# Whitening kernel: the tile stage in half rows, 112 tiles of 1568 pixels in 16 slots instead of 56 of 3136 in 8

## The chip, the cores and the metric

One core of a Trainium2 chip runs the whole program; the other cores are idle. The metric is device time in microseconds (us), the median of the runs. The engines are PE (TensorE, matrix products), ACT (ScalarE), DVE (VectorE), POOL (GpSimd) and SP (SyncE, which here only issues transfers). All large transfers go through the one queue that SP feeds, and 16 DMA engines work on it.

## The reference

The input x is 32 images of 256 channels with 56 x 56 pixels, float32 (103 MB). The channels form 16 groups of 16. Over all images and pixels, each group's covariance is computed, shrunk and factored, and the group is whitened with the inverse factor. A small gate (two matrices, a batch norm, clips) works on each image's channel means and gives one number per image and channel, which is added.

```python
xn = x - mean(x, axis=(0, 2, 3))
T = transpose(xn, (1, 0, 2, 3)).reshape(G, gs, -1)          # 16 groups of 16 channels
f_cov = einsum('gin,gjn->gij', T, T) / N
L = cholesky((1.0 - EPS) * f_cov + EPS * eye)
dec = einsum('gij,gjn->gin', inv(L), T)                      # whitened
x = transpose(dec.reshape(C, B, H, W), (1, 0, 2, 3))
y = mean(x, axis=(2, 3))
y = relu6(einsum('rc,bc->br', w_guide, y))
y = einsum('cr,br->bc', w_fuse, y)
y = relu6((y - bn_mean) * rsqrt(bn_var + BN_EPS) * bn_gamma + bn_beta)
out = x + y[:, :, None, None]
```

## The kernel before

x is read twice, in two stages, with a short serial part between.

**Moments, 0 to about 270 us.** Groups of 16 channels come in chunks (`load_chunk`, L330; transfers of 392 KB in rows of 784 pixels, 3136 B). ACT and DVE split them into float16 parts, PE sums their products. The last two groups (32 channels) stay in `chunks` on the chip ("kept"); they come in shorter rows (L354).

**Between, to about 292 us.** Totals, factorisation, the gate: small work on DVE, PE and ACT. During it the first eight tiles are loaded into `tiles`, which was PE's operand in the first stage and comes free part by part (`kept_summed`, `parts_of`).

**Tiles.** The other 224 channels are read again as `T` = 56 tiles of 128 rows by `HW` = 3136 pixels (a row is 12544 B, a tile 1568 KB). The first `TA` = 32 tiles are the first 128 channels of an image; the other 24 take 32 channels of four images. They use `TS` = 8 slots of `tiles`, a tile n in slot n % 8. For each tile, PE multiplies the tile's weights with `PIECES` = 7 pieces of `PW` = 448 pixels (L859; each float32 product is two passes) into `TB` = 4 banks of PSUM. ACT takes the even pieces (L478) and DVE the odd ones (L734): they add the bias and write back into the same slot. Then SP stores the tile (L362) and reloads the slot (L359). SP works in program order: the store of tile n+1, a wait for the store of tile n to have landed, the load of tile n+8. Tile 0 alone is stored in three parts (`FIRST`). After tiles 0 and 1 PE and DVE do some small work for the kept channels (`spread_mixed` and `spread_kept_weights`; `spread_kept_bias` and `take_kept_bias`).

From tile `QUAD0` = 4 on, one "quad" of the kept channels goes between two tiles, 49 in all: PE turns it (L879), ACT copies it (L488), PE whitens it (L892), DVE adds the bias (L741). When all quads are done, SP stores the kept channels in eight transfers (L393, rows of 3136 B), and then the last three tiles.

Of the kernel before, what the change touches and what calls it, by code (L numbers as in the profile page):

```python
# [25 lines left out]
P = 128  # L26
GS = 16
# [5 lines left out]
def whiten_and_gate(nc, x, w_guide, w_fuse, bn_gamma, bn_beta, bn_mean, bn_var, out):  # L33
    B, C, H, W_ = x.shape
# [27 lines left out]
    PAIR = 2 * GS  # L62
    TYPES = REST // PAIR
    TB_ALL = B * REST // P
    T = TA + TB_ALL
    TS = 8
    PIECES = 7
    PW = HW // PIECES
    FIRST = [0, 3, 5, PIECES]
    TB = 4  # L70
    QUAD0 = 4
    PX = 8
# [1 line left out]
    QUADS = J // QP  # L74
    PS = J // PX

    assert B * Q == P and J * Q == HW and JB * JW == J and 2 * GS * JW == P and PW * PIECES == HW
    assert HALVES == 2 and JB % 4 == 0 and T % TS == 0 and PAIR * Q == P and TYPES * PAIR == REST
    assert XS * CH * J == TS * HW and JB * P == TS * HW and PX * GS == P and QUADS * 2 == PS and QUAD0 + QUADS < T

    x_pix = x.rearrange("b c h w -> b c (h w)")
    out_pix = out.rearrange("b c h w -> b c (h w)")
# [2 lines left out]

    def kind_of(n):

        return 0 if n < TA else 1 + (n - TA) % TYPES

    def channels_of(dram, n):  # L90

        if n < TA:
            return dram[n, 0:P, :]
        t, u = (n - TA) % TYPES, (n - TA) // TYPES
        return dram[u * Q:(u + 1) * Q, P + t * PAIR:P + (t + 1) * PAIR, :].rearrange("b c f -> c b f")

    with ExitStack() as ctx:
        def sb(name, shape, dt=F32):
            return ctx.enter_context(nc.sbuf_tensor(name, shape, dt))
# [9 lines left out]
        kept_kw = chunks[:, :].rearrange("p (g c k w) -> p g c k w", g=HALVES, c=GS, w=JW)  # L109

        kept_spots = chunks[:, :].rearrange("p (g m k) -> p g m k", g=HALVES, k=PS)
        tiles = sb("tiles", [P, TS * HW])
        parts = tiles[:, :].bitcast(F16).rearrange("p (s k m) -> p s k m", s=2, m=P)
        hi = [parts[:, s, :, 0:GS * JW].rearrange("p k (c w) -> p c k w", w=JW) for s in range(2)]
        lo = [parts[:, s, :, GS * JW:P].rearrange("p k (c w) -> p c k w", w=JW) for s in range(2)]
# [169 lines left out]
        def parts_of(slot):  # L285

            g, at = slot // (TS // HALVES), slot % (TS // HALVES)
            end = (at + 1) * JB // (TS // HALVES)
            return part_index(g, [e >= end for e in ENDS[g]].index(True))

        def accumulated(g, e):
# [20 lines left out]

        def tile_bias(n):

            if n < TA:
                return bias[:, 0, n:n + 1]
            return mixed_bias[:, (n - TA) % TYPES, (n - TA) // TYPES:(n - TA) // TYPES + 1]
# [8 lines left out]
        def _(sp):  # L326
# [32 lines left out]
                sp.dma_start(tile_at[:, n % TS, :], channels_of(x_pix, n)).then_inc(tile_landed[n % TS], 16)  # L359

            def store_pieces(n, k0, k1):
                sp.dma_start(channels_of(out_pix[:, :, k0 * PW:k1 * PW], n),  # L362
                             tile_at[:, n % TS, k0 * PW:k1 * PW]).then_inc(tile_stored[n % TS], 16)

            def store_tile(n):
# [18 lines left out]
                sp.wait_ge(tile_stored[n % TS], stored(n))  # L384
                load_tile(n + TS)

            KEPT_AFTER = QUAD0 + QUADS
            for n in range(T - TS + 1, KEPT_AFTER):
                store_tile(n)
            sp.wait_ge(quad_taken, QUADS * HALVES)  # L390
# [22 lines left out]
        def _(act):  # L413
# [55 lines left out]
            nc.scalar.activation(root, pivots, ACT.Sqrt).then_inc(root_ready, 1)  # L469

            def take_tile(n):
                if n == TA:
                    act.wait_ge(mixed_ready, 1)
                for k in range(PIECES):
                    piece = n * PIECES + k
                    if piece % 2 == 0:
                        act.wait_ge(piece_ready, piece + 1)
                        nc.scalar.activation(tile_at[:, n % TS, k * PW:(k + 1) * PW], ps[:, piece % TB, 0:PW],  # L478
                                             ACT.Identity, bias=tile_bias(n)).then_inc(act_taken, 1)

            def copy_quad(j):

                act.wait_ge(quad_turned, j + 1)
                if j == 0:
                    act.wait_ge(mixed_ready, 1)
                if j >= 2:
                    act.wait_ge(quad_whitened, j - 1)
                nc.scalar.activation(turned[j % 2].rearrange("p n m -> p (n m)"), ps[:, TURN[j % 2], :],  # L488
                                     ACT.Copy).then_inc(quad_copied, 1)

            act.wait_ge(bias_ready, 1)
            for n in range(T):
                take_tile(n)
                if QUAD0 <= n < QUAD0 + QUADS:
                    copy_quad(n - QUAD0)

        @block.vector
        def _(dve):
# [248 lines left out]
            for n in range(T):  # L747
                take_tile(n)
                if n == 0:
                    spread_kept_weights()  # L750
                if n == 1:
                    take_kept_bias()
                if QUAD0 < n <= QUAD0 + QUADS:
                    take_quad(n - QUAD0 - 1)

        @block.tensor
        def _(pe):
# [115 lines left out]
            def turn_quad(j):  # L873

                if j >= 2:
                    pe.wait_ge(quad_copied, j - 1)
                for g in range(HALVES):
                    for n in range(2):
                        last = nc.tensor.transpose(ps[:, TURN[j % 2], (g * 2 + n) * P:(g * 2 + n + 1) * P],  # L879
                                                   kept_spots[:, g, :, j * 2 + n], ident[:, :])  # L880
                last.then_inc(quad_turned, 1)
# [15 lines left out]
            for n in range(T):  # L897
                whiten_tile(n)
                if n == 0:
                    spread_mixed()  # L900
                if n == 1:
                    spread_kept_bias()
                if QUAD0 <= n < QUAD0 + QUADS:
                    turn_quad(n - QUAD0)
                if QUAD0 < n <= QUAD0 + QUADS:
                    whiten_quad(n - QUAD0 - 1)


# [21 lines left out]
```

## Time and profile before

| | |
|---|---|
| median of 3 runs | 733.33 us (733.16 to 734.85) |
| profiled execution | 733.38 us, its span 731.6 us |
| PE, DVE, ACT busy | 572.9, 423.5, 384.3 us |
| moved by DMA | 295.99 MB, mean 405 GB/s |
| mean granted TensorE clock | 0.931 of full speed |

The span runs from the first to the last instruction of the profiled execution; what lies around it is 1.8 us. Busy times are means over stages with different limits, so a stage has to be read by itself. "Landing" is the moment when a transfer's semaphore tells that it is complete; "issue" is SP's instruction that starts it. A share of DMA above 1 means that packets of an engine overlap in the records.

### The profile page before, as it was taken

How to read it: one execution, taken by the hardware profiler on the slowest of the kernel's cores; microseconds unless marked ns; L12 is line 12 of the kernel's file. 1: busy time of each engine (PE TensorE's matmuls, PEld its weight loads, DVE VectorE, ACT ScalarE, POOL GpSimd, SP SyncE). 2: the span in 40 equal slices, each digit the busy share in tenths (PEclk: the TensorE clock that was granted, in tenths of full speed). 3: DMA queues.
4: the chain of work that ended last, by engine and by line, in shares of the span. 5: the costliest groups of instructions: out<-in, count | busy, mean ns of one | idle time of the engine just before them, and what ended most of it. 6: DMA issues, size and time to landing. Idle time of an engine off the chain costs nothing.

```text
span 731.6 us, 12167 instructions
## 1 busy us (share of the span) xinstructions
PE 572.9 (78%) x4599; PEld 416.7 (57%) x4599; DVE 423.5 (58%) x510; ACT 384.3 (53%) x868; POOL 0.7 (0%) x6
## 2 busy tenths in 40 slices
PE   0487687887688982999999999999999989998100
PEld 0486687887578972555666566656555555554000
DVE  5889989998989886444444444444444434443000
ACT  5888988988989960344344344444333333332000
POOL 0000000000000000000000000000000000000000
PEclk9998999999989995899999999999999999999655
DMA  8999999999999998599999999999999999999997
GB/s 329 410 407 408 410 410 410 410 410 410 410 410 388 364 392 362 222 362 420 426 425 428 427 419 425 431 427 426 428 431 430 428 425 428 430 429 427 414 402 334
DMA packets 66158, 295.99 MB, mean 405 GB/s; under 512 B 8456, under 2 KB 18768, under 8 KB 51920
## 3 DMA queue, kind: packets, MB, share of 16 engines
q1 hardware_dynamic: 65760, 295.46, 99.2%
q8 instruction: 18, 0.29, 0.2%
q10 hardware_dynamic: 368, 0.14, 0.1%
q14 instruction: 12, 0.10, 0.0%
HBM read 192.81 MB, written 102.76 MB: 404 GB/s over the span
## 4 chain that ended last, share of the span: by engine, by line
PE 34%; DMA 25%; SPq 24%; DVE 4%; issue 4%; ACT 2%; ACTq 0%; DVEq 0%
PE ps L859 25%; DMA out_dram<-tiles 20%; SPq L330 19%; DMA chunks<-in_x_dram 4%; SPq L354 4%; PE ps L892 3%; PE ps L773 3%; PE ps L879 2%; DMA tiles<-in_x_dram 2%; DVE tiles L566 1%; ACT tiles L432 1%; ACT tiles L447 1%; DVE small L660 1%; SPq L359 1%; DVE small L658 0%
## 5 line engine op out<-in xcount | busy, mean ns | idle before, releaser
L773 PE MATMUL ps<-tiles 128*128 128x128 f16 x3136 | 193.5, 228 | 65.8 <-DVE tiles L566 63.1
L773 PEld LDWEIGHTS ps<-tiles 128*128 128x128 f16 x3136 | 190.9, 103 | 68.8 <-issue 66.4
L566 DVE TENSOR_TENSOR tiles<-chunks,tiles 128x3136 f16<-128x3136 f32 x56 | 191.6, 3423 | 21.7 <-ACT tiles L432 21.3
L432 ACT ACTIVATE tiles<-chunks 128x784 f16<-128x784 f32 x224 | 189.1, 845 | 26.3 <-DMA chunks<-in_x_dram 16.8
L859 PE MATMUL ps<-tiles,weights 128*128 128x448 f32 x448 | 175.8, 545 | 0.0
L859 PE MATMUL ps<-tiles,small 128*128 128x448 f32 x336 | 132.4, 546 | 15.3 <-DMA tiles<-in_x_dram 15.3
L478 ACT ACTIVATE tiles<-ps,bias 128x448 f32<-128x448 f32 x112 | 70.9, 633 | 122.3 <-PE ps L859 122.3
L859 PEld LDWEIGHTS ps<-tiles,weights 128*128 128x128 f32 x448 | 83.8, 192 | 73.4 <-issue 73.1
L734 DVE TENSOR_SCALAR tiles<-ps,bias 128x448 f32<-128x448 f32 x112 | 76.6, 684 | 82.2 <-PE ps L859 82.2
L478 ACT ACTIVATE tiles<-ps,small 128x448 f32<-128x448 f32 x84 | 53.2, 633 | 106.4 <-PE ps L859 106.4
L734 DVE TENSOR_SCALAR tiles<-ps,small 128x448 f32<-128x448 f32 x84 | 57.5, 684 | 79.8 <-PE ps L859 79.8
L859 PEld LDWEIGHTS ps<-tiles,small 128*128 128x128 f32 x336 | 61.9, 190 | 73.4 <-issue 53.5
L741 DVE TENSOR_TENSOR chunks<-ps,kept_bias 128x256 f32<-128x256 f32 x98 | 37.1, 420 | 50.5 <-PE ps L892 50.5
L892 PE MATMUL ps<-spread_pixels,small 128*128 128x128 f32 x392 | 51.8, 275 | 0.0
L892 PEld LDWEIGHTS ps<-spread_pixels,small 128*128 128x128 f32 x392 | 48.2, 193 | 0.4 <-issue 0.4
L432 ACT ACTIVATION_READ_ACCUMULATOR tiles<-chunks x224 | 41.8, 187 | 0.0
L879 PEld LDWEIGHTS ps<-ident,chunks 128*128 128x128 f32 x196 | 30.7, 200 | 18.0 <-issue 18.0
L488 ACT ACTIVATE small<-ps 128x512 f32<-128x512 f32 x49 | 29.0, 593 | 13.9 <-PE ps L879 13.9
L447 ACT ACTIVATE tiles<-chunks 128x392 f16<-128x392 f32 (+3 forms) x80 | 34.6, 433 | 1.4 <-DMA chunks<-in_x_dram 0.7
L575 DVE TENSOR_TENSOR tiles<-chunks,tiles 128x1568 f16<-128x1568 f32 (+4 forms) x24 | 29.4, 1244 | 4.9 <-ACT tiles L447 4.8
L879 PE MATMUL ps<-ident,chunks 128*128 128x128 f32 x196 | 30.7, 279 | 0.0
L447 ACT ACTIVATION_READ_ACCUMULATOR tiles<-chunks 128x1 f32 x80 | 14.9, 186 | 0.0
(107 smaller groups left out, 61.7 us busy)
## 6 DMA issues: line engine op xcount, KB each, us to landing
chunks<-in_x_dram SPq DMA_DIRECT2D x240, 392.0 KB, 11.6
tiles<-in_x_dram SPq DMA_DIRECT2D x56, 1568.0 KB, 11.2
out_dram<-tiles SPq DMA_DIRECT2D x55, 1568.0 KB, 14.5
out_dram<-chunks SPq DMA_DIRECT2D x8, 1568.0 KB, 21.2
chunks<-in_x_dram SPq DMA_DIRECT2D x8, 304.0 KB, 8.0
chunks<-in_x_dram SPq DMA_DIRECT2D x4, 480.0 KB, 8.0
chunks<-in_x_dram SPq DMA_DIRECT2D x4, 288.0 KB, 6.1
out_dram<-tiles SPq DMA_DIRECT2D x2, 448.0 KB, 2.6
```

The costliest lines, as they stand in the source:

```text
L330: sp.dma_start(chunk_at[q:P:Q, slot, u * LO_C:(u + 1) * LO_C], x_quarter[q][:, bass.ds(first_channel + u * LO_C, LO_C), :]).then_inc(x_lan ...
L432: nc.scalar.activation(hi[s][:, c], chunk_kw[:, slot, c % CH], ACT.Identity, accum_out=sums[:, bass.ds(i * (2 * GS) + (s * GS + c), 1)]).t ...
L447: nc.scalar.activation(hi[g][:, c, k0:k1], kept_kw[:, g, c, k0:k1], ACT.Identity, accum_out=accumulated(g, e)[:, c:c + 1]).then_inc(hi_rea ...
L478: nc.scalar.activation(tile_at[:, n % TS, k * PW:(k + 1) * PW], ps[:, piece % TB, 0:PW], ACT.Identity, bias=tile_bias(n)).then_inc(act_tak ...
L566: nc.vector.tensor_tensor(lo[s][:, c:c + LO_C], chunk_kw[:, slot, u * LO_C:(u + 1) * LO_C], hi[s][:, c:c + LO_C], ALU.subtract).then_inc(l ...
L575: nc.vector.tensor_tensor(lo[g][:, c:c + LO_C, k0:k1], kept_kw[:, g, c:c + LO_C, k0:k1], hi[g][:, c:c + LO_C, k0:k1], ALU.subtract).then_i ...
L734: nc.vector.tensor_scalar(tile_at[:, n % TS, k * PW:(k + 1) * PW], ps[:, piece % TB, 0:PW], tile_bias(n), None, ALU.add).then_inc(dve_take ...
L741: nc.vector.tensor_tensor(kept_spots[:, g, :, j * 2:(j + 1) * 2].rearrange("p (c w) n -> p c w n", w=PX), ps[:, WHITE[j % 2], g * 2 * P:(g ...
L773: last = nc.tensor.matmul(cov[s], parts[:, s, k, :], parts[:, s, k, :], start=(k == 0), stop=(k == JB - 1))
L859: nc.tensor.matmul(ps[:, piece % TB, 0:PW], tile_weights[kind_of(n)], tile_at[:, n % TS, k * PW:(k + 1) * PW], start=True, stop=True).then ...
L879: last = nc.tensor.transpose(ps[:, TURN[j % 2], (g * 2 + n) * P:(g * 2 + n + 1) * P], kept_spots[:, g, :, j * 2 + n], ident[:, :])
L892: last = nc.tensor.matmul(ps[:, WHITE[j % 2], (g * 2 + n) * P:(g * 2 + n + 1) * P], turned[j % 2][:, g * 2 + n, :], spread_pixels[:, g, :] ...
```

## The change

The tiles are cut in half along their pixels (`ROWS` = 2). There are 112 half tiles of 128 rows by `HWR` = 1568 pixels (6272 B a row, 784 KB) in 16 slots of half the size, so `tiles` takes the same space. A half tile has 4 pieces of 392 pixels, in place of 3.5 of 448. Each wait, store and reload in SP's program now stands for half a tile. Half tile 0 is stored in two parts of two pieces. The work after "tile 0" and "tile 1" now follows half tiles 0 and 1; a quad follows the second half of each tile. `parts_of` rounds up, since the 16 slots don't end on whole parts.

```diff
-    T = TA + TB_ALL
-    TS = 8
-    PIECES = 7
-    PW = HW // PIECES
-    FIRST = [0, 3, 5, PIECES]
+    ROWS = 2
+    HWR = HW // ROWS
+    T = (TA + TB_ALL) * ROWS
+    TS = 8 * ROWS
+    PIECES = 4
+    PW = HWR // PIECES
+    FIRST = [0, 2, PIECES]
...
     def kind_of(n):
 
+        n = n // ROWS
         return 0 if n < TA else 1 + (n - TA) % TYPES
 
-    def channels_of(dram, n):
-
+    def channels_of(dram, n, k0=0, k1=PIECES):
+
+        f0 = n % ROWS * HWR
+        n = n // ROWS
+        cols = dram[:, :, f0 + k0 * PW:f0 + k1 * PW]
         if n < TA:
-            return dram[n, 0:P, :]
+            return cols[n, 0:P, :]
         t, u = (n - TA) % TYPES, (n - TA) // TYPES
-        return dram[u * Q:(u + 1) * Q, P + t * PAIR:P + (t + 1) * PAIR, :].rearrange("b c f -> c b f")
+        return cols[u * Q:(u + 1) * Q, P + t * PAIR:P + (t + 1) * PAIR, :].rearrange("b c f -> c b f")
...
-        tiles = sb("tiles", [P, TS * HW])
+        tiles = sb("tiles", [P, TS * HWR])
...
-            end = (at + 1) * JB // (TS // HALVES)
+            end = -(-(at + 1) * JB // (TS // HALVES))
...
             def store_pieces(n, k0, k1):
-                sp.dma_start(channels_of(out_pix[:, :, k0 * PW:k1 * PW], n),
+                sp.dma_start(channels_of(out_pix, n, k0, k1),
                              tile_at[:, n % TS, k0 * PW:k1 * PW]).then_inc(tile_stored[n % TS], 16)
...
-            KEPT_AFTER = QUAD0 + QUADS
+            KEPT_AFTER = (QUAD0 + QUADS) * ROWS
...
-                if QUAD0 <= n < QUAD0 + QUADS:
-                    turn_quad(n - QUAD0)
-                if QUAD0 < n <= QUAD0 + QUADS:
-                    whiten_quad(n - QUAD0 - 1)
+                if n % ROWS == 1 and QUAD0 <= n // ROWS < QUAD0 + QUADS:
+                    turn_quad(n // ROWS - QUAD0)
+                if n % ROWS == 1 and QUAD0 < n // ROWS <= QUAD0 + QUADS:
+                    whiten_quad(n // ROWS - QUAD0 - 1)
```

In SP's program, at the start of the tile stage, loads (`tiles<-in_x_dram`) and stores (`out_dram<-tiles`) with rows x elements stood like this before, with what each waits for:

```order
L359 DMA tiles<-in_x_dram 128x3136 [waits kept_summed] x8
L362 DMA out_dram<-tiles 128x1344 [waits dve_taken,act_taken]
L362 DMA out_dram<-tiles 128x896 [waits dve_taken,act_taken] x2
L359 DMA tiles<-in_x_dram 128x3136 [waits tile_stored0]
L362 DMA out_dram<-tiles 128x3136 [waits dve_taken,act_taken] x2
L359 DMA tiles<-in_x_dram 128x3136 [waits tile_stored1]
```

And at the same place now:

```order
L366 DMA tiles<-in_x_dram 128x1568 [waits kept_summed] x16
L369 DMA out_dram<-tiles 128x784 [waits dve_taken,act_taken] x2
L366 DMA tiles<-in_x_dram 128x1568 [waits tile_stored0]
L369 DMA out_dram<-tiles 128x1568 [waits dve_taken,act_taken] x2
L366 DMA tiles<-in_x_dram 128x1568 [waits tile_stored1]
```

The order of kinds is the same, but each row stands for half the bytes, and the first store needs 784 pixels of each row where it needed 1344.

On DVE, the small work after the first tile (`small` and `spread_pixels` written from `ident`, `ps` and `bias`) stood here before, between the evictions (`tiles<-ps,bias`):

```order
L734 TENSOR_SCALAR tiles<-ps,bias 128x448 x3
L699 COPY small<-bias 128x128
L701 COPY small<-ident 128x384
L704 TENSOR_TENSOR spread_pixels<-ps,same_pixel 128x256
L707 TENSOR_TENSOR small<-ps,small 128x96
L711 TENSOR_TENSOR small<-small,same_lane 128x384
L734 TENSOR_SCALAR tiles<-ps,bias 128x448 x4
```

And now:

```order
L741 TENSOR_SCALAR tiles<-ps,bias 128x392 x2
L706 COPY small<-bias 128x128
L708 COPY small<-ident 128x384
L711 TENSOR_TENSOR spread_pixels<-ps,same_pixel 128x256
L714 TENSOR_TENSOR small<-ps,small 128x96
L718 TENSOR_TENSOR small<-small,same_lane 128x384
L741 TENSOR_SCALAR tiles<-ps,bias 128x392 x2
```

The five instructions now stand after DVE's two pieces of half tile 0, that is in the middle of the old tile 0.

## Rows read from the trace of the kernel before

**Rows 1.** The page, part 2: DMA share in tenths and GB/s, 40 slices.
```profile
span 731.6 us, 12167 instructions
...
DMA  8999999999999998599999999999999999999997
GB/s 329 410 407 408 410 410 410 410 410 410 410 410 388 364 392 362 222 362 420 426 425 428 427 419 425 431 427 426 428 431 430 428 425 428 430 429 427 414 402 334
```

**Rows 2.** Windows: stretch, length, busy of each engine, PEclk, DMA share, GB/s.
```profile
60.00:200.00 140.00, 108.33 (x1764) 106.81 (x1764) 125.59 (x55) 123.57 (x285) 0.00 (x0) 0.93 1.03 410
268.00:284.00 16.00, 5.40 (x90) 4.62 (x87) 14.65 (x53) 1.24 (x8) 0.00 (x0) 0.76 1.01 428
289.00:298.00 9.00, 8.40 (x22) 5.12 (x22) 2.02 (x8) 1.27 (x2) 0.00 (x0) 0.57 0.10 39
298.00:304.00 6.00, 6.00 (x19) 3.09 (x18) 4.13 (x9) 2.04 (x4) 0.00 (x0) 1.00 0.67 268
304.00:314.00 10.00, 10.00 (x34) 5.50 (x33) 4.71 (x9) 3.88 (x7) 0.00 (x0) 1.00 0.88 341
314.00:340.00 26.00, 26.00 (x90) 14.74 (x89) 11.77 (x19) 11.34 (x19) 0.00 (x0) 1.00 1.00 390
340.00:500.00 160.00, 160.00 (x628) 97.12 (x627) 76.27 (x133) 66.45 (x110) 0.00 (x0) 1.00 1.01 426
500.00:660.00 160.00, 147.95 (x566) 88.58 (x565) 67.94 (x119) 59.68 (x98) 0.00 (x0) 1.00 1.01 428
686.00:712.00 26.00, 0.00 (x0) 0.00 (x0) 0.00 (x0) 0.00 (x0) 0.00 (x0) 0.50 1.03 403
714.00:726.00 12.00, 0.00 (x0) 0.00 (x0) 0.00 (x0) 0.00 (x0) 0.00 (x0) 0.50 1.03 430
```

**Rows 3.** The chain that ended last, in order of time: start, us, what.
```profile
306.89 15.87 PE ps L859 x42
...
329.84 5.26 PE ps L859 x14
335.57 0.89 PE ps L892 x8
336.46 5.26 PE ps L859 x14
...
511.74 14.26 DMA out_dram<-tiles
526.66 14.28 DMA out_dram<-tiles
```

**Rows 4.** SP's waits: us in total, times, longest us.
```profile
SPq L359 <- DMA out_dram<-tiles: 282.5, 48, 7.3
```

**Rows 5.** SP in order of time: start, us, transfers (first the hole, then later).
```profile
297.75 3.34 SPq L362 DMA_DIRECT2D out_dram<-tiles  x3
303.27 0.34 SPq L359 DMA_DIRECT2D tiles<-in_x_dram  x1
306.87 6.39 SPq L362 DMA_DIRECT2D out_dram<-tiles  x2
...
518.55 0.55 SPq L359 DMA_DIRECT2D tiles<-in_x_dram  x1
519.20 0.75 SPq L362 DMA_DIRECT2D out_dram<-tiles  x1
526.02 0.55 SPq L359 DMA_DIRECT2D tiles<-in_x_dram  x1
```

**Rows 6.** The page, part 5: evictions on DVE; busy us, mean ns, idle before.
```profile
L734 DVE TENSOR_SCALAR tiles<-ps,bias 128x448 f32<-128x448 f32 x112 | 76.6, 684 | 82.2 <-PE ps L859 82.2
...
L741 DVE TENSOR_TENSOR chunks<-ps,kept_bias 128x256 f32<-128x256 f32 x98 | 37.1, 420 | 50.5 <-PE ps L892 50.5
```

**Rows 7.** PE's first tile and DVE beside it, in order of time.
```profile
292.37 7.69 PE L859 MATMUL ps<-tiles,weights 128*128 128x448 f32 x14
...
295.84 0.68 DVE L734 TENSOR_SCALAR tiles<-ps,bias 128x448 f32<-128x448 f32 x1 [2.87 <-PE ps L859]
...
299.95 0.22 DVE L699 COPY small<-bias 128x128 f32<-128x128 f32 x1
...
301.28 0.56 DVE L711 TENSOR_TENSOR small<-small,same_lane 128x384 f32<-128x384 f32 x1
```

**Rows 8.** The page, part 6: transfers, count, KB each, median us from issue to landing.
```profile
chunks<-in_x_dram SPq DMA_DIRECT2D x240, 392.0 KB, 11.6
...
out_dram<-tiles SPq DMA_DIRECT2D x2, 448.0 KB, 2.6
```

More of the change, by code:

```diff
@@ L75, in whiten_and_gate @@
     PS = J // PX
-    assert B * Q == P and J * Q == HW and JB * JW == J and 2 * GS * JW == P and PW * PIECES == HW
+    assert B * Q == P and J * Q == HW and JB * JW == J and 2 * GS * JW == P and PW * PIECES == HWR
     assert HALVES == 2 and JB % 4 == 0 and T % TS == 0 and PAIR * Q == P and TYPES * PAIR == REST
-    assert XS * CH * J == TS * HW and JB * P == TS * HW and PX * GS == P and QUADS * 2 == PS and QUAD0 + QUADS < T
+    assert XS * CH * J == TS * HWR and JB * P == TS * HWR and PX * GS == P and QUADS * 2 == PS and (QUAD0 + QUADS) * ROWS < T
     x_pix = x.rearrange("b c h w -> b c (h w)")
@@ L313, in tile_bias @@
         def tile_bias(n):
+            n = n // ROWS
             if n < TA:
@@ L471, in take_tile @@
             def take_tile(n):
-                if n == TA:
+                if n == TA * ROWS:
                     act.wait_ge(mixed_ready, 1)
@@ L493, in _ @@
                 take_tile(n)
-                if QUAD0 <= n < QUAD0 + QUADS:
-                    copy_quad(n - QUAD0)
+                if n % ROWS == 1 and QUAD0 <= n // ROWS < QUAD0 + QUADS:
+                    copy_quad(n // ROWS - QUAD0)
         @block.vector
@@ L752, in _ @@
                     take_kept_bias()
-                if QUAD0 < n <= QUAD0 + QUADS:
-                    take_quad(n - QUAD0 - 1)
+                if n % ROWS == 1 and QUAD0 < n // ROWS <= QUAD0 + QUADS:
+                    take_quad(n // ROWS - QUAD0 - 1)
         @block.tensor
@@ L902, in _ @@
                     spread_kept_bias()
-                if QUAD0 <= n < QUAD0 + QUADS:
-                    turn_quad(n - QUAD0)
-                if QUAD0 < n <= QUAD0 + QUADS:
-                    whiten_quad(n - QUAD0 - 1)
+                if n % ROWS == 1 and QUAD0 <= n // ROWS < QUAD0 + QUADS:
+                    turn_quad(n // ROWS - QUAD0)
+                if n % ROWS == 1 and QUAD0 < n // ROWS <= QUAD0 + QUADS:
+                    whiten_quad(n // ROWS - QUAD0 - 1)
 _INS = ['x', 'L1_conv_w_guide', 'L1_conv_w_fuse', 'L1_conv_bn_gamma', 'L1_conv_bn_beta', 'L1_conv_bn_mean',
```

## Prediction, written before the result was known

> **What bounds the kernel now.** The page's two rows of DMA share and GB/s come first, because they show one resource busy from end to end: the share is 9 tenths in all but a few of the 40 slices, and the dent lies in slices 15 to 18 [rows 1]. The windows then give the level of each stretch [rows 2]. From 340 to 660 us the queue moves 426 and 428 GB/s at a share of 1.01, while PE goes from fully busy to partly idle without the rate changing. So the transfers set the pace, not an engine. The chain of waits says the same in order of time: until about 511 us it runs along PE, whose tile and quad take 5.26 and 0.89 us and some small gaps, 6.6 us a tile; from 511.74 us it is a store of 14.26 us every 14.9 us, two tiles' worth [rows 3]. PE had eight tiles loaded ahead, spends them at its faster pace, and then waits for loads. SP's own longest wait is for stores to finish, 282.5 us in 48 waits [rows 4]. The steady cycle is 7.46 us for one load and one store of 1568 KB (518.55 to 526.02, one load issue to the next; SP's two issues take 0.55 and about 0.75 us of it) [rows 5].
>
> Two things can therefore change the end: bytes per us while the queue is full, and the time in which it has nothing to move. The second is one hole. From 289 to 298 us the queue moves 39 GB/s, then 268, 341 and 390 up to 340 us [rows 2]. Against 428 that is 9 x 389/428 = 8.2 us, then 2.2, 2.0 and 2.3: together 14.8 us. The hole begins when the eight preloads have landed, and it ends when stores of whitened tiles can be issued and free slots for the next loads.
>
> **What doesn't matter.** PE streams the same columns: 7 pieces of 448 or 8 of 392 are both 3136, with two passes each. The 42 passes of 15.87 us are 0.38 us each [rows 3], so 0.33 us at 392 columns if time goes by columns, and 16 of them take 5.3 us again. The evictions get more numerous (224 in place of 196 on each of ACT and DVE). Even if the shorter ones cost as much as the long ones, DVE has 4 x 0.68 + 2 x 0.42 = 3.6 us of work per tile [rows 6], under the 7.46 us cycle: the cost is nothing as long as the transfers set the pace, and would appear at 7.5 us a tile. SP issues twice as many transfers: 4 issues, 2.6 us, in the same cycle [rows 5]. The preloads become 16 transfers; they have until 292.37 us, when PE takes the first tile [rows 7], and that instant hangs on the small matrix work, not on them. At the end, the eight kept stores stand between the same bytes as before, and the queue is full there (403, then 430 GB/s) [rows 2].
>
> **The rate of half rows (a loss).** A tile's transfer has 128 rows of 12544 B; now it will be two transfers with 128 rows of 6272 B. The trace has no such row but has both neighbours. Loads: rows of 3136 B (the chunks, 128 rows a transfer) run at 410 GB/s, rows of 12544 B (preloads) at 428 [rows 2]. For the 1.606 MB of a tile that is 3.916 and 3.751 us, 0.165 us for the three further rows that each long row is cut into; half rows add one, so 0.055 us. Stores: 3136 B rows (the kept stores, 686 to 712 us) at 403, 12544 B rows (714 to 726) at 430: 3.984 and 3.734 us, 0.083 us for one further row. I take cost by the count of rows because loads at both sizes have 128 rows over 16 DMA engines in a transfer, so that what a transfer costs by itself is in it too. After the hole 48 loads and 56 stores remain: 48 x 0.055 + 56 x 0.083 = 2.6 + 4.7 = **+7.3 us**. Bounds: nothing, if half rows run like whole ones; and 48 x 0.165 + 56 x 0.25 = 21.9 us, if they run like quarter rows.
>
> A rule speaks against this change more strongly. The Trainium skill (DMA: Bandwidth & Descriptors, sections Bandwidth and Anatomy of one DMA) asks for transfers of at least 1 MiB, and puts about 2.0 us fixed beside the bytes; a half tile is 784 KB. If that were paid in line, its sum would be 104 x 2.0 = 208 us more. Rows of this case disagree: 392 KB transfers follow each other at 410 GB/s, one per 0.98 us, though each takes 11.6 us from issue to landing [rows 2, 8]. The fixed part is hidden while others are queued; where they aren't is the last rival below.
>
> **The hole (a gain).** The fixed part of a lone transfer: the two 448 KB stores land 2.6 us after issue, 1.07 us of it bytes at 428 GB/s, so 1.5 us; I put 0.85 before the first byte and 0.65 behind the last (a choice).
> - First store. Now it waits for three pieces of 448 columns and is issued at 297.75 us [rows 5]; it will wait for two of 392. DVE began to evict the second piece at 295.84, 3.47 us after PE started [rows 7]. In this stretch the granted clock is at its low level (0.57 on average over 289 to 298) [rows 2], so the columns count: x 392/448 gives 295.4, and 0.68 us later the store can go, at 296.1. First byte at 296.95, done at 297.9.
> - Second part of that half tile: pieces 2 and 3, ready at about 298.4, bytes 299.25 to 300.2, landed at 300.9.
> - First reload: issued at 303.27 now [rows 5], as all of tile 0 must be stored. It will go at 300.9, bytes from 301.8 to 303.7.
> - Second half tile: DVE has the spread work of 1.9 us (299.95 to 301.84 now) [rows 7], which moves ahead of its pieces. So they are done at about 301.6, and their store joins the queue behind the reload, until 305.6.
> - Third half tile: ready at 305.1, its bytes at 305.95, a gap of 0.35 us. PE then gives a half tile per 2.7 us, faster than the 3.75 us of a half store and half load, so no later gap follows. In the kernel as it is, tile 2's store is issued 6 us after tile 1's of 306.87, with the queue empty between [rows 5].
>
> The stretches without work sum to 7.05 (289.9 to 296.95) + 1.35 + 1.6 + 0.35 = 10.35 us. The same count on the times of now, from the issues in [rows 5], gives 8.7 (to 297.75 + 0.85), 0.4 between the parts of tile 0, 1.5 around the reload at 303.27, and 2.2 ahead of tile 2's store (the reload's and tile 1's bytes end at 311.6; the store is issued at the end of its row, near 312.9): 12.8. The other 2.0 us of the 14.8 are lower rates while the queue is short (298 to 340 us). Carried over wholly, the new hole is 12.35 (gain 2.4 us); not at all, 10.35 (gain 4.4 us). The queue will be short for about 10 us (297 to 307) in place of 42, so I carry 10/42 of it, 0.5 us: **-3.9 us**.
>
> **Sum.** The profiled execution took 733.38 us beside its span of 731.6 us, and the median of the runs is 733.33, the same for this purpose. 733.38 + 7.3 - 3.9 = **736.8 us**. With the gain at its two ends 736.3 to 738.3.
>
> **Rivals.**
> - *Faster: half rows move like whole ones.* Then only the hole remains: 733.4 - 3.9 = 729.5. For it: a long row could be moved in pieces inside the engine anyway. Against it: 410 against 428 and 403 against 430, from one queue [rows 2]. It decides the sign once a further row costs less than half of what I take (3.9 us in all). 0.10.
> - *They cancel.* The quarter rows may be slow for a reason that halves share only in part (they start at other addresses; the kept stores take 512 rows in a transfer). At half the price, 3.6 us, and with the gain at 3.9 to 4.4: 732.6 to 733.1. 0.24.
> - *Half rows run like quarter rows.* 733.4 + 21.9 - 3.9 = 751.4. Nothing but the lack of a row speaks for it. 0.03.
> - *The queue runs dry.* SP issues a load only when the store of that slot has landed. At that moment the queue holds one load and one store, 7.5 us of work now and 3.8 us then. It decides when landing notice, issue and first byte (0.65 + 0.55 + 0.85, some 2.1 us) exceed the 3.8. The rate of 314 to 340 us, 390 GB/s, kept up over the 180 MB that remain (104 x 1.606 and 12.8 of kept stores), would cost 180/0.390 - 180/0.427 = 40 us: about 770. The margin of 1.7 us is against it. 0.03, the chance that small transfers pay their fixed part included.
>
> **How the numbers follow.** The forecast has 0.60, its own range 735.6 to 738.9. The chances of the rivals are 0.10, 0.24, 0.03 and 0.03. Within 0.3% (2.2 us, about what a measurement of this kernel tells from no change) is 731.2 to 735.5. So faster is 0.10, same 0.24, slower 0.66. The range takes in the cancelling case with 1 us below it and, above the 738.3, 2 us for a dearer row: 731.5 to 740.5; the first, third and fourth rivals lie outside.
>
> **What would show it.** Right: 418 to 422 GB/s in the stretches that now have 426 and 428, at the same DMA share; a load issue every 3.8 us; the first store issued near 296 us and the first reload near 301; a hole of about 11 us by the same count; PE waiting for loads in the last third. Wrong: 426 or more in the steady stretch (the first rival), about 410 (the third), or a share under 1.0 there (the fourth); a DVE or ACT that is late, seen as stores waiting for evictions in the steady stretch; a reload that does not move ahead of 303.

## The result: 809.77 us, 10.3% slower

The changed kernel took 809.77 us (median of 4 runs, 807.73 to 811.63) beside 733.25 us for the kernel before (4 runs, 731.74 to 734.85). The ratio is 1.1031, with a 95% interval of 1.101 to 1.1052. The prediction, 736.8 us with a range to 740.5, missed it by 73 us.

### The profile after

The page, part 2, of the changed kernel (DMA share in tenths and GB/s, 40 slices), against [rows 1]:

```profile
span 806.8 us, 12673 instructions
...
DMA  9999999999999959999999999999999999999998
GB/s 342 409 406 410 410 410 410 410 410 410 410 382 326 423 229 368 397 343 357 359 338 344 342 348 362 355 343 346 345 351 352 359 322 333 340 349 359 418 402 347
```

The share looks as full as before, with the dent no deeper. Only the line below shows the loss: from slice 17 to slice 36 (counted from 0) it reads 322 to 362 GB/s, where it read 419 to 431 before from slice 18 on. The windows, in the columns of [rows 2], give it by stretch (the last two lie in the kept stores and the last tiles, where 686 to 726 us lay before):

```profile
268.00:284.00 16.00, 5.43 (x91) 4.65 (x88) 14.66 (x53) 1.24 (x8) 0.00 (x0) 0.75 1.02 423
289.00:298.00 9.00, 8.40 (x26) 5.47 (x26) 2.43 (x9) 1.17 (x2) 0.00 (x0) 0.58 0.34 137
298.00:304.00 6.00, 6.00 (x24) 3.88 (x25) 3.97 (x12) 2.11 (x4) 0.00 (x0) 1.00 0.59 172
304.00:314.00 10.00, 10.00 (x32) 5.72 (x31) 4.85 (x8) 4.34 (x8) 0.00 (x0) 1.00 0.96 329
314.00:340.00 26.00, 26.00 (x99) 16.41 (x98) 12.30 (x22) 12.02 (x21) 0.00 (x0) 1.00 1.02 422
340.00:500.00 160.00, 146.75 (x603) 95.29 (x602) 69.72 (x128) 63.11 (x108) 0.00 (x0) 0.98 0.99 347
500.00:660.00 160.00, 125.55 (x489) 77.52 (x487) 56.94 (x106) 51.51 (x88) 0.00 (x0) 0.97 0.97 345
760.00:785.00 25.00, 0.00 (x0) 0.00 (x0) 0.00 (x0) 0.00 (x0) 0.00 (x0) 0.50 1.03 402
790.00:802.00 12.00, 0.00 (x0) 0.00 (x0) 0.00 (x0) 0.00 (x0) 0.00 (x0) 0.50 1.02 420
```

Where SP issues transfers without waiting for landings, half rows run as forecast: 423 as preloads, 420 at the end. From 314 to 340 us they still reach 422, and from 340 to 660 us it is 347 and 345, though in both stretches each load goes out at the landing of a store, with the same work queued behind it. SP's loads in order of time show where the loss sets in:

```profile
315.10 0.34 SPq L366 DMA_DIRECT2D tiles<-in_x_dram  x1
318.91 0.34 SPq L366 DMA_DIRECT2D tiles<-in_x_dram  x1
...
330.49 0.34 SPq L366 DMA_DIRECT2D tiles<-in_x_dram  x1
334.32 0.34 SPq L366 DMA_DIRECT2D tiles<-in_x_dram  x1
339.34 0.34 SPq L366 DMA_DIRECT2D tiles<-in_x_dram  x1
```

Up to 334.32 us five distances in a row are 3.81 to 3.90 us, as forecast; the next is 5.02. PE, full until 500 us before, now idles from 340 us on: it waits for loads.

The chain that ended last, in order of time (start, us, what), shows what took PE's place:

```profile
422.54 5.27 PE ps L866 x16
432.99 8.64 DMA out_dram<-tiles
441.64 7.03 DMA tiles<-in_x_dram
451.06 8.77 DMA out_dram<-tiles
```

Until about 430 us the chain runs along PE as in [rows 3]. Then a store and a load issued at its landing follow each other: 432.99 + 8.64 = 441.63, the landing of the store, and at 441.64 the load goes out. SP's waits for stores grew from the 282.5 us of [rows 4]:

```profile
SPq L366 <- DMA out_dram<-tiles: 327.7, 96, 6.3
```

SP in order of time (start, us, transfers), first the hole and then the steady stretch, against [rows 5]:

```profile
296.18 2.25 SPq L369 DMA_DIRECT2D out_dram<-tiles  x2
300.48 0.34 SPq L366 DMA_DIRECT2D tiles<-in_x_dram  x1
301.48 3.86 SPq L369 DMA_DIRECT2D out_dram<-tiles  x2
307.73 0.34 SPq L366 DMA_DIRECT2D tiles<-in_x_dram  x1
...
441.64 0.34 SPq L366 DMA_DIRECT2D tiles<-in_x_dram  x1
...
445.43 0.34 SPq L366 DMA_DIRECT2D tiles<-in_x_dram  x1
...
450.62 0.34 SPq L366 DMA_DIRECT2D tiles<-in_x_dram  x1
...
454.40 0.34 SPq L366 DMA_DIRECT2D tiles<-in_x_dram  x1
...
459.85 0.34 SPq L366 DMA_DIRECT2D tiles<-in_x_dram  x1
```

The loads go out 3.79, 5.19, 3.78 and 5.45 us apart. Every second distance is the forecast 3.8 us; the other is 1.4 to 1.7 us too long. The same 15 us in 40 slices of 0.375 us (DMA share in tenths, GB/s):

```profile
DMA  9989999976799999898999989899999997388996
GB/s 435 435 368 468 435 435 435 335 134 151 167 251 251 318 301 251 318 418 368 468 385 435 445 368 468 368 435 385 418 468 418 452 218 151 117 268 318 318 284 217
```

So the queue isn't evenly slower. It runs at some 420 GB/s, and every 9 us falls for about 3.4 us (443.0 to 446.4, then from 452.0) to between 117 and 318. The share stays at 6 to 9 tenths meanwhile, but for one slice of 3 in the second fall: rows are under way, only slowly. From the landings in the trace, the load of 441.64 landed 3.25 us after the transfer ahead of it, where the others follow by 1.9; the loads of 450.62 and 459.85 took 3.5 and 3.8 us. Stores stay at 1.9.

The evictions of the page, part 5, answer to [rows 6]; those of part 6 (KB each, median us from issue to landing) to [rows 8]:

```profile
L741 DVE TENSOR_SCALAR tiles<-ps,bias 128x392 f32<-128x392 f32 x128 | 80.1, 626 | 111.7 <-PE ps L866 111.7
...
tiles<-in_x_dram SPq DMA_DIRECT2D x112, 784.0 KB, 7.3
...
out_dram<-tiles SPq DMA_DIRECT2D x2, 392.0 KB, 2.4
```

The evictions are off the path: DVE idles before them for PE.

### The profile page after: what moved, and what is told of

It reads as the page before. It is cut to its first block, busy times and chain, and to the rows that moved or that the text cites. A ratio compares the mean times of both kernels' runs of the same rounds, so it can differ in the third digit from the quotient of the medians.

```text
span 806.8 us, 12673 instructions
## 1 busy us (share of the span) xinstructions
PE 595.6 (74%) x4711; PEld 443.4 (55%) x4711; DVE 429.4 (53%) x538; ACT 393.7 (49%) x896; POOL 0.7 (0%) x6
## 4 chain that ended last, share of the span: by engine, by line
DMA 37%; PE 29%; SPq 14%; DVE 5%; issue 4%; ACT 3%; ACTq 0%; DVEq 0%
PE ps L866 20%; DMA out_dram<-tiles 19%; DMA tiles<-in_x_dram 14%; SPq L337 11%; PE ps L780 6%; DMA chunks<-in_x_dram 4%; SPq L361 3%; DVE tiles L573 3%; PE ps L899 2%; ACT tiles L439 2%; PE ps L886 1%; ACT tiles L454 1%; DVE small L667 1%; ACT tiles L485 0%; DVE small L665 0%
## 5 line engine op out<-in xcount | busy, mean ns | idle before, releaser
L780 PE MATMUL ps<-tiles 128*128 128x128 f16 x3136 | 195.5, 229 | 63.7 <-DVE tiles L573 60.7
L780 PEld LDWEIGHTS ps<-tiles 128*128 128x128 f16 x3136 | 192.9, 104 | 66.7 <-issue 64.5
L866 PE MATMUL ps<-tiles,weights 128*128 128x392 f32 x512 | 181.7, 507 | 18.6 <-DMA tiles<-in_x_dram 18.6
L866 PE MATMUL ps<-tiles,small 128*128 128x392 f32 x384 | 149.8, 538 | 47.6 <-DMA tiles<-in_x_dram 47.1
L866 PEld LDWEIGHTS ps<-tiles,weights 128*128 128x128 f32 x512 | 96.7, 195 | 87.8 <-DMA tiles<-in_x_dram 24.9
L485 ACT ACTIVATE tiles<-ps,bias 128x392 f32<-128x392 f32 x128 | 75.1, 587 | 134.3 <-PE ps L866 134.3
L741 DVE TENSOR_SCALAR tiles<-ps,bias 128x392 f32<-128x392 f32 x128 | 80.1, 626 | 111.7 <-PE ps L866 111.7
L866 PEld LDWEIGHTS ps<-tiles,small 128*128 128x128 f32 x384 | 74.6, 204 | 109.3 <-DMA tiles<-in_x_dram 63.5
L741 DVE TENSOR_SCALAR tiles<-ps,small 128x392 f32<-128x392 f32 x96 | 60.1, 626 | 131.1 <-PE ps L866 131.1
L485 ACT ACTIVATE tiles<-ps,small 128x392 f32<-128x392 f32 x96 | 56.4, 587 | 141.5 <-PE ps L866 141.5
L454 ACT ACTIVATION_READ_ACCUMULATOR tiles<-chunks 128x1 f32 x80 | 14.8, 186 | 0.0
```

Of the source, the lines that this page charges most:

```text
L454: nc.scalar.activation(hi[g][:, c, k0:k1], kept_kw[:, g, c, k0:k1], ACT.Identity, accum_out=accumulated(g, e)[:, c:c + 1]).then_inc(hi_rea ...
L741: nc.vector.tensor_scalar(tile_at[:, n % TS, k * PW:(k + 1) * PW], ps[:, piece % TB, 0:PW], tile_bias(n), None, ALU.add).then_inc(dve_take ...
L780: last = nc.tensor.matmul(cov[s], parts[:, s, k, :], parts[:, s, k, :], start=(k == 0), stop=(k == JB - 1))
L866: nc.tensor.matmul(ps[:, piece % TB, 0:PW], tile_weights[kind_of(n)], tile_at[:, n % TS, k * PW:(k + 1) * PW], start=True, stop=True).then ...
```

## The experiments

They vary either the rows and transfers or what stands in the queue. "Behind" means: transfers already issued and queued behind the store that SP waits for. In the kernel before this is a load and a store of 1568 KB, 7.5 us; in the changed kernel a load and a store of 784 KB, 3.8 us. The theory is that 3.8 us behind are too few; the rivals are something in the half rows themselves (their start, their length, the transfers' size).

**Three stores ahead, from half tile 24.** SP issues the store of n+3, not n+1, before it waits for that of n.

```diff
+            LAG, RAMP = 3, 24
+            issued = [2]
             for n in range(1, T - TS):
-                store_tile(n + 1)
+                while issued[0] <= n + (1 if n < RAMP else LAG):
+                    store_tile(issued[0])
+                    issued[0] += 1
                 sp.wait_ge(tile_stored[n % TS], stored(n))
                 load_tile(n + TS)
...
```

> The changed kernel, with the stores of half tiles issued three ahead of the awaited one instead of one (from half tile 24 on), so that the queue holds about as many bytes at each wait as before the change. Theory A (the halved queue leaves too few bytes behind the store that is waited for, and the engines stall at the change from one transfer to the next): the steady stretch goes from 347 to about 420 GB/s and the run to 735 to 745 us. Theory B (a second half of a row, which begins at byte 6272, no multiple of 256, makes its load slow: every second load takes 3.3 to 3.9 us, the others 1.9): nothing changes, 805 to 815 us, 340 to 350 GB/s.

It took 757.58 us (one run; the kernel before 733.63), more than the 735 to 745 expected, since the first 24 half tiles keep the short queue. Its DMA row from 400 to 440 us (a slice is 1 us) and its steady window:

```profile
GB/s 408 347 226 226 295 345 395 408 276 358 408 295 201 295 232 376 420 408 427 439 427 408 430 414 427 408 427 433 427 420 427 420 427 427 414 433 433 427 401 433
```

```profile
500.00:660.00 160.00, 143.03 (x583) 89.59 (x582) 67.85 (x125) 61.04 (x104) 0.00 (x0) 1.00 1.02 423
```

The same half transfers change from one behaviour to the other within a microsecond, at about 416 us, when the stores ahead have reached the queue. This points at the queue and not at the rows.

**Rows cut at multiples of 256 B.** The halves have 1600 and 1536 pixels, 6400 and 6144 B, so that every row starts at a multiple of 256 B.

```diff
+    CUT = 1600
...
+    def width(n):
+
+        return (CUT if n % ROWS == 0 else HW - CUT) // PIECES
...
-        f0 = n % ROWS * HWR
+        f0, pw = n % ROWS * CUT, width(n)
...
```

> The changed kernel, with each row cut after 1600 pixels (6400 B, a multiple of 256 in the row and in the slot) instead of 1568; pieces of 400 and 384 pixels. Theory A (too few bytes queued): nothing changes, 805 to 815 us. Theory B (the start of the second half): the slow loads vanish, the steady stretch goes to about 420 GB/s and the run to 732 to 742 us.

```profile
340.00:500.00 160.00, 144.26 (x588) 92.91 (x587) 68.18 (x127) 61.91 (x105) 0.00 (x0) 0.99 0.98 350
```

813.75 us (one run), 350 GB/s: the start of the rows is not the cause. The Trainium skill (DMA: Bandwidth & Descriptors, How a descriptor splits into AXI transactions) says that a read that doesn't start at a multiple of 256 B fetches bytes it can't use; this run does not show that it matters here.

**Whole tiles, each transfer issued as two.** The kernel before, with loads and stores cut into two half-row transfers (`LOADS, STORES = 2, 2`), and with loads alone (`2, 1`). Waits, slots and bytes behind stay as they were.

```diff
-                sp.dma_start(tile_at[:, n % TS, :], channels_of(x_pix, n)).then_inc(tile_landed[n % TS], 16)
+                for c in range(LOADS):
+                    f0, f1 = c * HW // LOADS, (c + 1) * HW // LOADS
+                    sp.dma_start(tile_at[:, n % TS, f0:f1],
+                                 channels_of(x_pix[:, :, f0:f1], n)).then_inc(tile_landed[n % TS], 16)
...
```

> The kernel before, whole tiles, slots, pieces and waits as they were, but each load and each store of a whole tile issued as two transfers of half rows. The queue holds the same bytes at each wait as before. Theory A (too few bytes queued): only the price of the rows, about 741 us (7 to 8 us over 733), 420 GB/s. Theory B (the start of the second half): the loads of second halves are slow here too, 48 x 1.6 us, 805 to 820 us.

> As the run before with whole tiles, but only the loads are issued as two transfers of half rows; the stores stay whole. Theory A (too few bytes queued): about 737 us. Theory B, if it is the load alone that suffers from its start: about 810 us; if it takes a store of half rows beside it: about 737 us as well, and then the stores decide.

```profile
340.00:500.00 160.00, 159.67 (x627) 96.90 (x626) 75.60 (x132) 66.72 (x109) 0.00 (x0) 1.00 1.02 418
```

Both cut: 742.43 us, 8.8 more than the kernel before beside it; loads alone: 735.68, 2.05 more (one run each). The first has the changed kernel's transfers, twice as many of 784 KB, and runs at 418 GB/s. So the forecast's price of the half rows (2.6 for loads, 7.3 in all) is of the right size, as far as one run each can tell (17 runs of the kernel before lie between 732.42 and 736.88), and neither row length nor transfer size makes the loss.

**Whole rows, short queue.** The kernel before with rows uncut, but each transfer takes every other row of a tile, 64 rows; waits, stores and reloads go by such halves, one store ahead.

```diff
-            return dram[n, 0:P, :]
+            return dram[n, c:P:step, :]
...
+            for h in range(2, 2 * (T - TS)):
+                n, c = h // 2, h % 2
+                store_half((h + 1) // 2, (h + 1) % 2)
+                sp.wait_ge(half_stored[c][n % TS], half_count(n))
+                load_half(n + TS, c)
...
```

> The kernel before, rows of 12544 B uncut, but each whole tile moved as two transfers of every other row (64 rows each), with stores, waits and reloads in SP's order by such halves, one store ahead, as in the changed kernel. The queue then holds half the bytes at each wait, with no row cut. If the short queue alone is the cause: the steady stretch falls to 340 to 360 GB/s, 800 to 815 us. If it takes cut rows as well: about 426 GB/s and 731 to 738 us.

```profile
340.00:500.00 160.00, 143.25 (x538) 85.31 (x536) 64.80 (x114) 56.96 (x93) 0.00 (x0) 0.97 0.96 339
```

816.84 us (one run; 734.15 before), 339 GB/s: the loss without any half row.

**Two and three stores ahead from the start.** The first experiment's edit with LAG 2 and 3, RAMP 6.

> The changed kernel with stores issued two half tiles ahead of the awaited one from half tile 6 on: as many bytes in the queue at each wait as before the change (7.6 us of work), in half rows. If the bytes queued decide: 418 to 423 GB/s in the steady stretch, and 733.4 + 8.8 (the price of half rows in both directions, measured) - 2.4 (the smaller hole) = 740 us, 737 to 743. If it takes three ahead: 347 to 400 GB/s and above 755 us.

> As the run with two ahead, but three ahead from half tile 6 on. If two are enough, three bring nothing more: 737 to 743 us, within 2 us of it. If the queue needs more than before the change had, this is the faster one.

```profile
289.00:298.00 9.00, 8.41 (x26) 5.37 (x24) 2.37 (x8) 1.17 (x2) 0.00 (x0) 0.56 0.26 104
298.00:304.00 6.00, 6.00 (x25) 3.89 (x25) 4.14 (x12) 1.93 (x4) 0.00 (x0) 1.00 0.59 170
304.00:314.00 10.00, 10.00 (x32) 5.83 (x31) 4.67 (x8) 4.53 (x8) 0.00 (x0) 1.00 0.96 322
314.00:340.00 26.00, 26.00 (x98) 16.33 (x98) 12.47 (x22) 11.84 (x21) 0.00 (x0) 1.00 1.01 391
340.00:500.00 160.00, 160.00 (x676) 106.22 (x675) 78.63 (x145) 71.24 (x121) 0.00 (x0) 1.00 1.02 423
```

741.48 and 741.39 us; ratios to the kernel before 1.0099 (1.008 to 1.0117) and 1.01 (1.0082 to 1.0118). Two stores ahead put the 7.5 us back behind the awaited store, and 68 of the 76.5 us are gone. A third one adds nothing. What is left, some 7.3 us, is what the forecast asked for the rows alone, so no gain from the hole is to be seen in it (the first four lines are the hole's; they are counted further down).

**Half tiles in the hole, whole tiles after it.** The first eight half tiles as in the changed kernel, then pairs of half tiles in one transfer with whole rows.

```diff
+        EARLY = 8
...
+            for n in range(EARLY, T - TS, ROWS):
+                store_tile(n + ROWS, ROWS)
+                wait_stored(n)
+                load_tile(n + TS, ROWS)
...
```

> The changed kernel's tiles, pieces and slots, but only the first eight half tiles are stored, and their slots reloaded, as half rows; all other loads and stores move two neighbouring slots at once, whole rows of 12544 B in the order and depth of the kernel before. If the short queue and the rows are all that the change costs and the smaller hole all that it gains: 733.4 - 2.4 + about 0.6 = 731.6 us, 729.5 to 733. If the finer pieces or the changed order cost something of their own: 734 us or more.

734.21 us, ratio 0.9998 (0.9986 to 1.001): no gain, above the 729.5 to 733 expected. Its first store and reload go out early (296.04, 300.96), but the hole, counted as in the prediction, is 15.5 us where it was 14.8. No version tried beats the kernel before.

**How much must be behind.** Two kernels on one chip, both edited from (half) tile 6 on, `RAMP` = 6. In half tiles (`LAG` = 2): SP waits for the store of n, then issues the store of n+2 and the load of n+16, so that three half transfers are behind. In whole tiles: it waits for n, then stores n+1 and loads n+8, so that one whole transfer is behind.

```diff
...
-                store_tile(n + 1)
+                if n <= RAMP:
+                    store_tile(n + 1)
+                    issued[0] += 1
                 sp.wait_ge(tile_stored[n % TS], stored(n))
+                if n >= RAMP:
+                    store_tile(n + LAG)
+                    issued[0] += 1
                 load_tile(n + TS)
...
```

And in whole tiles:

```diff
...
-                store_tile(n + 1)
+                if n < RAMP:
+                    store_tile(n + 1)
                 sp.wait_ge(tile_stored[n % TS], stored(n))
+                if n >= RAMP:
+                    store_tile(n + 1)
                 load_tile(n + TS)
```

> Half tiles; from half tile 6 on SP waits for the store of half tile n, then issues the store of n+2 and the load of n+16. Behind the store that is waited for, three half transfers are queued (some 5.6 us of work), between the two of the changed kernel (3.8 us, 809.8) and the four of lag 2 (7.5 us, 741.5). If a gap of about 4.5 us has to be covered (notice, two issues, first byte, and the lag of the slowest engine), 5.6 us are enough: 740 to 744 us, 417 to 423 GB/s from 340 to 660 us. If the need is nearer to 7 us, the rate falls between: 760 to 790 us and 360 to 400 GB/s. I expect the first, 6 in 10.

> Whole tiles of the kernel before; from tile 6 on SP waits for the store of tile n, then issues the store of n+1 and the load of n+8. Behind the store that is waited for, one whole transfer is queued: 3.75 us of work, as many bytes as two half transfers, in the long rows. If the work queued counts, the loss of the changed kernel returns: 340 to 370 GB/s from 340 to 660 us, 795 to 830 us. If the number of transfers behind it counts, one is worse than two: over 830 us. If it is something that half transfers alone have, 733 to 745 us.

```profile
340.00:500.00 160.00, 160.00 (x678) 106.33 (x677) 78.56 (x146) 71.28 (x121) 0.00 (x0) 1.00 1.02 422
```

Three behind: 741.35 us (ratio 1.0109, 1.008 to 1.0138), 422 GB/s: 5.6 us are enough. One whole transfer: 762.00 us (1.0391, 1.0361 to 1.0421), 399 and 391 GB/s, which no theory had put there. 28.7 us over 42 waits are 0.7 us a wait; the changed kernel loses 68 us over its 96 waits, also 0.7 each. Halving the tile doubles the waits. That the price goes by the wait alone is not shown, since the two also differ in what is issued first.

**One half transfer behind.** The last edit, in half tiles: 1.9 us behind.

> Half tiles; from half tile 6 on SP waits for the store of half tile n, then issues the store of n+1 and the load of n+16. One half transfer (1.9 us of work) is queued behind the store that is waited for. In the changed kernel the loads were issued 3.8 and 5.2 to 5.8 us apart by turns: with two transfers behind, two waits are under way by turns, and the longer distance is the time that must be covered from the end of one store to the first bytes of what is issued upon it. Theory A, that this time is a fixed 4.4 (whole tiles, one behind) to 5.5 us: a cycle of 6.3 to 7.4 us for each half tile, 217 to 255 GB/s from 340 to 660 us. Theory B, that the time is 2.1 to 2.6 us as in a lone transfer, and the rest is the lag of one DMA engine behind the others, which goes away when the queue runs empty: a cycle of 4.0 to 4.5 us, 357 to 400 GB/s. I expect something between, nearer to B: 300 to 360 GB/s, 800 to 860 us.

821.31 us (1.1196, 1.1118 to 1.1273). SP in order of time, the stores that it issues at each landing:

```profile
441.10 0.33 SPq L369 DMA_DIRECT2D out_dram<-tiles  x1
...
445.18 0.33 SPq L369 DMA_DIRECT2D out_dram<-tiles  x1
...
449.27 0.33 SPq L369 DMA_DIRECT2D out_dram<-tiles  x1
...
455.57 0.33 SPq L369 DMA_DIRECT2D out_dram<-tiles  x1
...
459.67 0.33 SPq L369 DMA_DIRECT2D out_dram<-tiles  x1
```

Four of the first seven cycles are 4.08 to 4.10 us: 1.9 for the new store and 2.2 from the end of one store to the first bytes of the next. So the prediction's 2.1 us is right for these cycles. From the landings in the trace, they are the ones in which the 16 DMA engines end the awaited store within 0.25 to 0.45 us of each other. The other cycles are 4.5 to 6.3 us long and hold a slow load; in the longest, from 449.27, the engines end that load 2.75 us apart. With half the work behind, the rate is 346 and 338 GB/s, hardly under that of the changed kernel, and within what was expected between the two theories: neither a fixed turn of 4.4 us and more, nor the 2.2 us alone.

**A store first, at the depth of the changed kernel.** Three behind, but before it issues, SP also waits for the load behind the awaited store. Then a store and a load are left, 3.8 us, and what SP issues first is a store.

```diff
...
                 sp.wait_ge(tile_stored[n % TS], stored(n))
+                if n >= RAMP:
+                    sp.wait_ge(tile_landed[(n - LAG) % TS], landed(n + TS - LAG))
+                    store_tile(n + LAG)
+                    issued[0] += 1
                 load_tile(n + TS)
...
```

> The kernel with three half transfers behind the awaited store (741.4), with one wait more: before SP issues the store of half tile n+2 and the load of n+16, it also waits until the load of n+14 has landed, which is next in the queue behind the store of n. Then one store and one load (3.8 us) are left in the queue, as in the changed kernel, but what SP issues first at that moment is a store and not a load. In the kernel before, the first reload into the empty queue takes 6.9 us from issue to landing, 3.1 us more than its bytes, where a lone store takes 1.5 us more than its bytes. Theory A, that the price of the turn is that of a lone load (some 3.7 us with notice and issue, against 3.8), and a store's is 2.1: full rate, 415 to 423 GB/s from 340 to 660 us, 740 to 746 us. Theory B, that 3.8 us behind are too few whatever is issued first: 340 to 360 GB/s, 795 to 815 us. Whole tiles with one transfer of 3.75 us behind and the store issued first went at 399 and 391 GB/s, so something between is the likeliest: 380 to 420 GB/s, 741 to 775 us.

```profile
340.00:500.00 160.00, 151.96 (x632) 98.76 (x631) 73.31 (x135) 66.12 (x113) 0.00 (x0) 1.00 1.00 374
```

783.39 us (1.067, 1.0612 to 1.0729), 374 GB/s, above the range given as likeliest, and between theories A and B. Against 741.4 and 809.8: with a store first 26 of the 68 us come back, and 42 stay lost. So 3.8 us are too few even when a store goes first. That the 26 us come from what is issued first is not shown, since the last wait of this kernel is for a load's landing and not a store's.

The steady stretch of all of them:

| behind the awaited transfer | issued first | GB/s, 340 to 500 and to 660 us | us |
|---|---|---|---|
| load and store, whole: 7.5 us (before) | load | 426, 428 | 733.3 |
| four halves: 7.5 us | load | 423, 417 | 741.5 |
| three halves: 5.6 us | store | 422, 416 | 741.4 |
| one whole: 3.75 us | store | 399, 391 | 762.0 |
| two halves: 3.8 us | store | 374, 373 | 783.4 |
| two halves: 3.8 us (the change) | load | 347, 345 | 809.8 |
| two halves in whole rows: 3.75 us | load | 339, 345 | 816.8 |
| one half: 1.9 us | store | 346, 338 | 821.3 |

## Why the prediction was wrong

- **The step that failed** is in the rival *The queue runs dry*: "It decides when landing notice, issue and first byte (0.65 + 0.55 + 0.85, some 2.1 us) exceed the 3.8", and "The margin of 1.7 us is against it", with a chance of 0.03. The mechanism was named, and it is what happened; its price was not that of the transfer in question. 0.65 and 0.85 came from two lone *stores* of 448 KB [rows 8], but what SP issues at that moment is a *load*. The trace of before holds such a load: the first reload of 303.27 us [rows 5], into an empty queue. The view of DMA issues of 303.2 to 303.7 us of the kernel before, with the median from issue to landing:

```profile
tiles<-in_x_dram SPq DMA_DIRECT2D x1, 1568.0 KB, 6.9
```

  That is 6.9 - 3.75 = 3.1 us beyond its bytes, twice a store's 1.5. In the changed kernel the load of 300.48 has 5.2 us, 3.3 beyond its 1.9. With a load's 3.1 and the issue's 0.55 the turn would take 3.7 us against 3.8, no margin at all. But that is not the whole of it. Five loads of the changed kernel, issued from 309.60 to 326.59 us at the landings of stores with 3.8 us behind, land 1.9 us after the transfer ahead of them, so nothing is lost; the one of 330.49, which takes 3.1 us and lands at 337.37, is the first slow one. And the store-first run, which should have had the 1.7 us of margin, loses 42 of the 68 us.

  What the prediction put at nothing is the lag between the 16 DMA engines. SP's notice comes with the last of them: the last engine ends the store at 441.63 us, and the load goes out at 441.64. From the landings in the trace, they end the lone stores that gave the 0.65 within 0.2 us of each other, and the transfers of 315 to 330 us of the changed kernel within 0.5 to 0.8. In the load that lands at 337.37 they end 2.1 us apart, and from 340 to 500 us the median is 2.5. The engine that is 2.5 us ahead when SP gets the notice has used up that much of its 3.8. Added to the 2.1, that is 4.6 us, above 3.8 and under the 5.6 that were enough; with the 0.6 of 315 to 330 us it is 2.7, and nothing was lost (both are estimates from these numbers). That too little was queued is shown by the runs; that the lag is what took the margin is argued from these times, since no run sets it.
- The price given for that rival, 390 GB/s and 770 us, was taken from the stretch of 314 to 340 us [rows 2], where PE is busy throughout and SP waits 9 us in all for evictions: it prices something else. It was 347 and 345. The sign named for this rival, a share under 1.0, did appear, but only as 0.99 and 0.97.
- **The small transfers.** The prediction let the Trainium skill's rule (DMA: Bandwidth & Descriptors, Bandwidth and Anatomy of one DMA) rest, since the fixed part "is hidden while others are queued". Cut transfers at an unchanged depth (418 GB/s, +8.8 us) agree with that. What it left out is that the change cuts what is queued, by half. The 2 us of the Trainium skill (DMA: Bandwidth & Descriptors, Anatomy of one DMA), given there for transfers that GpSimd issues, lie between the 1.5 us of a lone store and the 2.7 to 3.3 of a lone half load here, which SP issues.
- **The rate of half rows** was right in size: +7.3 us forecast; +7.3 with two stores ahead if the hole gave nothing there, +8.8 in whole tiles, where loads alone took 2.05 for the forecast's 2.6. With 5.6 us and more behind, the rate is 416 to 423 GB/s, about the 418 to 422 forecast.
- **The hole** began to fill earlier as forecast, but that gave little or nothing. First store 296.18 (296.1 forecast), first reload 300.48 (300.9), third half tile's store 305.0 (305.1). But the reload's bytes were to be done at 303.7, and it landed at 305.7: a load priced as a store. So the second reload went out at 307.73, and landed 5.5 us later. By the same count the changed kernel's hole is 6.1 + 3.6 + 2.3 + 0.4 = 12.4 us (10.85 forecast, 14.8 before), but that of two stores ahead 6.8 + 3.6 + 2.5 + 2.2 = 15.1, and that of half tiles in the hole alone 15.5. So the forecast gain of 3.9 us is 2.4 in the changed kernel by this count, and none in those two. Without the short queue the forecast would still have missed: with two stores ahead the time is 741.5, above the range's 740.5.
- **What doesn't matter** held: SP waits for an eviction of ACT 49 times, at most 0.9 us, and both evicting engines wait for PE.

The sum: 733.3, 7.3 to 8 us for the rows with the hole in it, and 68 for the short queue.

## What to carry to other kernels

Halving a tile in a ring of slots halves what stays queued behind the store that is waited for, unless the stores go out further ahead at the same time; count that work in us, and keep more of it than the longest turn (here 5.6 us were enough; 3.8 were not, but for the first turns). Price the turn by the kind of transfer that is issued at it: the trace often holds one lone transfer of each kind, and a lone load isn't a lone store. A lone transfer doesn't show how far the DMA engines lag behind each other in a full queue; their landings do. And read the rate beside the DMA share, since a full share hides slow rows.

## What the runs showed of the hardware that was not expected

- A load into an empty queue takes 2.7 to 3.3 us beyond its bytes (784 KB in 4.6 us with another load right behind it, in the run with both cut, and in 5.2 in the changed kernel, where a store follows it at 301.48), a store 1.5. In 40 slices of 0.2 us from 300 us of the changed kernel, the load issued at 300.48 begins at 301.4 and moves at 94 to 251 GB/s for its first 1.2 us, much like the dips at 443 us above:

```profile
DMA  0000000992648889996895999989999999999997
GB/s 0 0 0 0 0 0 0 251 220 94 94 125 220 314 314 314 282 345 251 282 376 188 345 376 408 408 345 439 408 439 470 376 376 376 408 376 502 470 408 314
```

- At a rate of 345 GB/s the DMA share is still 0.97 to 0.99.
- With too little behind, the rate doesn't fall in proportion: 3.8 and 1.9 us give 347 and 346 GB/s. The loss comes in single transfers. From 340 to 660 us of the changed kernel, 35 of 69 loads land 2.5 to 5.6 us after the transfer ahead of them, where 1.9 is usual, and none of the stores does. With 1.9 us behind, 22 loads and 16 stores take over 2.4 us.
- The 16 DMA engines drift apart, and at the same depth the rate follows. From the landings in the trace, the first and the last engine end a transfer 0.6 us apart (median of 315 to 330 us) in the changed kernel, at 422 GB/s from 314 to 340 us. With rows cut at multiples of 256 B and with whole rows in a short queue it is 1.5 us there, at 357 and 351 GB/s. In the first experiment they end 2.7 us apart just before 416 us and 2.5 after it, where only the stores ahead are new, and the loss ends. In the kernel before they end 3.3 us apart (340 to 500 us), and with 7.5 us behind nothing is lost.
- What sets the engines apart is not settled. In the changed kernel the last engine ends 0.1 us behind the other 15 in the store of 334.31 us, and 1.2 us behind them in the next transfer. A packet of 16 KB on another queue begins at 334.04 us and takes 1.0 us; the view of 333 to 337 us calls it instruction:

```profile
q8 instruction: 1, 0.02, 1.6%
```

  In the kernel before such a packet begins at 330.72, and the last engine goes from 0.1 to 1.2 us behind; with one whole transfer behind it is 331.38, and 0.0 to 1.5. With three halves behind it is 334.03, and 0.1 to 1.0. With two stores ahead the packet of 335.06 leaves no such step. It is a match of times, and no run here moves these packets.
